# Centring the output weight, putting the last quad's projection products in the score ring, and reordering the start of the feed-forward

## What was changed

W_O is centred once over its output dimension (`centre_wo`, on VectorE in the first quad), so that each row of the projection has mean zero and `x1` needs only a multiply and an add: `make_x1` moves from GpSimd (three passes over 128x512) to VectorE (four of 128x128), as does the normalisation of `xn2`. GpSimd keeps the inverse roots. In the last quad the transposes and projections of tiles 0 to 2 take units of the score ring in turn with the halves, and ScalarE copies them out (`POSTS`, `LAST_SLOT`, `slot_free`). `attnT` gets two buffers. The input of the feed-forward for tile 1 is made in the last quad; ScalarE makes all of `xTh`. The flag that chooses the feed-forward's branch is loaded at step (3, 10) of the last quad. In the first segment the last two weighings and the last tile's transpose stand behind the gating, and tile 3's projection is in segment 0. `FFN_PLAN` stays as it is.

```diff
+POSTS = {(1, 6): ("turn", 0), (2, 0): ("project", 0), (2, 6): ("turn", 1), (2, 8): ("project", 1), (3, 6): ("turn", 2), (3, 8): ("project", 2)}
+UNITS = []
+for _s, (_t, _nth, _, _) in enumerate(STEPS):
+    UNITS += [("half", 2 * _s), ("half", 2 * _s + 1)] + ([POSTS[_t, _nth]] if (_t, _nth) in POSTS else [])
+LAST_SLOT = {unit: n % SLOTS for n, unit in enumerate(UNITS)}
+LAST_USER = {unit: UNITS[n - SLOTS] if n >= SLOTS else ("half", SLOT_USED[n] - 1) for n, unit in enumerate(UNITS)}
...
-LN2_ORDER = [("att", 0), ("ffn", 0), ("att", 1), ("att", 2), ("ffn", 1), ("att", 3), ("ffn", 2), ("ffn", 3)]
+LN2_ORDER = [(what, t) for t in range(NT) for what in ("att", "ffn")]
...
-        attnT = sb("attnT", [128, TILE])
+        attnT = sb("attnT", [128, 2, TILE])
...
-        B_MID = [7, 6, 6, 7]
-        B_FLAG, B_XT, B_YT = 6, 6, 7
+        B_MID = 7
+        B_FLAG, B_XT, B_YT = 7, 6, 7
...
             def root(what):
...
-            def make_x1(t):
-                y, blocks = yb[:, t % 2, :, :], slice(NB * t, NB * (t + 1))
-                pool.wait_ge(rstd_ready, LN2_NTH["att", t] + 1)
-                normalised_add(x1[:, blocks, :], x_sb[:, blocks, :], y, y, LN2_SLOT["att", t], t, x1_ready)
-            def make_xn2(t):
-                what = ("ffn", t)
+            for what in LN2_ORDER[:5]:
                 root(what)
-                slot, y, src = LN2_SLOT[what], xn2[:, t % 2, :, :], x1[:, NB * t:NB * (t + 1), :]
-                pool.wait_ge(rstd_ready, LN2_NTH[what] + 1)
-                wait(pool, t2_done, t - 1)
-                pool.tensor_tensor(y, src, mv[:, slot, :, 0:1].to_broadcast([128, NB, D]), ALU.subtract).then_inc(xn2_sub, 1)
-                pool.wait_ge(xn2_sub, t + 1)
-                pool.tensor_tensor(y, y, rstd[:, slot, :].unsqueeze(2).to_broadcast([128, NB, D]), ALU.mult).then_inc(xn2_ready, 1)
-            root(("att", 0))
-            make_x1(0)
-            make_xn2(0)
-            root(("att", 1))
-            make_x1(1)
-            root(("att", 2))
-            make_x1(2)
             pool.sem_inc(o_ready, 1)
-            between = {(-1, 3): [(make_xn2, 1), (root, ("att", 3)), (make_x1, 3), (root, ("ffn", 2)), (root, ("ffn", 3))]}
+            between = {(-1, 3): [(root, ("ffn", 2))], (0, 1): [(root, ("att", 3))], (0, 2): [(root, ("ffn", 3))]}
             def gpsimd_segment(t, kind, prev):
...
-                    normalised_add(o, o, o_y[:], o_y[:], 0, t + (NT - 1), o_ready)
+                    normalised_add(o, o, o_y[:], o_y[:], 0, t - 1, o_ready)
...
                     if stage == "up":
...
+            def copy_attnT(t, bank):
+                act.wait_ge(at_done, t + 1)
+                wait(act, wo_done, t - 1)
+                act.activation(attnT[:, t % 2, :], ps[:, bank, :], ACT.Copy).then_inc(attnT_ready, 1)
+            def copy_y(t, bank):
+                act.wait_ge(wo_done, t + 1)
+                wait(act, x1_ready, t - 1)
+                act.activation(yb[:, t % 2, :, :].rearrange("p n d -> p (n d)"), ps[:, bank, :], ACT.Copy).then_inc(y_copied, 1)
+            def ffn_input_hi(t):
+                act.wait_ge(t2_done, t + 1)
+                act.activation(xTh[:, t * TILE:(t + 1) * TILE], ps[:, B_XT, :], ACT.Copy).then_inc(xTh_ready, 1)
+            scalar_extra = {(3, 5): [(ffn_input_hi, 0)], (3, 10): [(ffn_input_hi, 1)]}
             def exps(q, s):
...
+                in_last = isinstance(q, int) and q == NQ - 1
...
                 for half in range(2):
...
-                    slot = 2 * SLOT[h]
+                    slot = 2 * (LAST_SLOT["half", h] if in_last else SLOT[h])
                     act.activation(p_sb[:, s % PBUF, 2 * half:2 * half + 2, c0:], ps[:, slot:slot + 2, c0:],
                                    ACT.Exp, scale=SCALE).then_inc(exp_done, 1)
+                if in_last and (t, nth) in POSTS:
+                    what, tile = POSTS[t, nth]
+                    {"turn": copy_attnT, "project": copy_y}[what](tile, 2 * LAST_SLOT[what, tile])
+                if in_last:
+                    run(scalar_extra, (t, nth))
...
             def evacuate_last():
...
-            def ffn_input_hi(t):
-                act.wait_ge(t2_done, t + 1)
-                act.activation(xTh[:, t * TILE:(t + 1) * TILE], ps[:, B_XT, :], ACT.Copy).then_inc(xTh_ready, 1)
-            def copy_attnT(t):
-                act.wait_ge(at_done, t + 1)
-                act.wait_ge(wo_done, t)
-                act.activation(attnT[:], ps[:, B_MID[t], :], ACT.Copy).then_inc(attnT_ready, 1)
             def gated_hi(m):
...
-                (-1, "gate", 1): [(gated_hi, 0)], (-1, "gate", 2): [(evacuate_last,), (gated_hi, 1)],
-                (-1, "gate", 3): [(gated_hi, 2), (copy_attnT, NT - 1), (gated_hi, 3)], (0, "h1", 1): [(ffn_input_hi, 1)]}
+                (-1, "gate", 1): [(gated_hi, 0)], (-1, "gate", 2): [(gated_hi, 1)],
+                (-1, "gate", 3): [(gated_hi, 2), (gated_hi, 3), (evacuate_last,)],
+                (0, "h1", 2): [(copy_attnT, NT - 1, B_MID)], (0, "h2", 0): [(ffn_input_hi, 2)], (0, "h2", 2): [(ffn_input_hi, 3)]}
...
             def scalar_segment(t, kind, prev):
...
-            def copy_attnT(t):
-                dve.wait_ge(at_done, t + 1)
-                wait(dve, wo_done, t)
-                dve.tensor_copy(attnT[:], ps[:, B_MID[t], :]).then_inc(attnT_ready, 1)
-            def take_y(t):
-                dve.wait_ge(wo_done, t + 1)
-                wait(dve, x1_ready, t - 1)
-                dve.tensor_copy(yb[:, t % 2, :, :].rearrange("p n d -> p (n d)"), ps[:, B_MID[t], :]).then_inc(y_copied, 1)
+            def centre_wo():
+                dve.bn_stats(wo_stat[:], wo_sb[:]).then_inc(wo_stats, 1)
+                dve.wait_ge(wo_stats, 1)
+                dve.bn_aggr(wo_mv[:], wo_stat[:]).then_inc(wo_stats, 1)
+                dve.wait_ge(wo_stats, 2)
+                dve.tensor_scalar(wo_c[:], wo_sb[:], wo_mv[:, 0:1], None, ALU.subtract).then_inc(wo_ready, 1)
+            def projected(t, n):
+                return ps[:, B_MID, n * D:(n + 1) * D] if t == NT - 1 else yb[:, t % 2, n, :]
             def stats_att(t):
-                dve.wait_ge(y_copied, t + 1)
-                stats(lambda n: yb[:, t % 2, n, :], LN2_NTH["att", t], LN2_SLOT["att", t])
+                dve.wait_ge(*((wo_done, NT) if t == NT - 1 else (y_copied, t + 1)))
+                stats(lambda n: projected(t, n), LN2_NTH["att", t], LN2_SLOT["att", t])
+            def make_x1(t):
+                dve.wait_ge(rstd_ready, LN2_NTH["att", t] + 1)
+                for n in range(NB):
+                    i = dve.scalar_tensor_tensor(x1[:, NB * t + n, :], projected(t, n),
+                                                 rstd[:, LN2_SLOT["att", t], n:n + 1], x_sb[:, NB * t + n, :], ALU.mult, ALU.add)
+                i.then_inc(x1_ready, 1)
             def stats_ffn(t):
...
             def ffn_input(t):
...
-                dve.wait_ge(t2_done, t + 1)
-                if t != 1:
-                    dve.tensor_copy(xTh[:, cols], ps[:, B_XT, :]).then_inc(xTh_ready, 1)
...
-                (1, 3): [(all_lo,)], (1, 4): [(any_lo,)], (1, 6): [(copy_flag,)], (2, 4): [(copy_attnT, 0)], (2, 6): [(take_y, 0)],
-(3, 0): [(stats_att, 0)], (3, 4): [(copy_attnT, 1)], (3, 5): [(stats_ffn, 0)],(3, 6): [(take_y, 1)], (3, 7): [(stats_att, 1)], (3, 9): [(ffn_input, 0)], (3, 11): [(copy_attnT, 2)],(3, 13): [(take_y, 2)], (3, 14): [(stats_att, 2)]}
+                (1, 3): [(all_lo,)], (1, 4): [(any_lo,)],
+                (2, 2): [(stats_att, 0)], (2, 4): [(make_x1, 0)], (2, 6): [(copy_flag,), (stats_ffn, 0)], (2, 8): [(norm_ffn, 0)], (2, 11): [(stats_att, 1)],
+                (3, 1): [(make_x1, 1)], (3, 4): [(stats_ffn, 1)], (3, 6): [(ffn_input, 0)], (3, 7): [(norm_ffn, 1)],
+                (3, 11): [(ffn_input, 1)], (3, 12): [(stats_att, 2)], (3, 14): [(make_x1, 2)]}
             def vector_step(q, s):
...
+                if prev and s == 1:
+                    centre_wo()
...
-                (-1, "up", 2): [(normalise, NQ - 1, NT - 1)], (-1, "up", 3): [(stats_ffn, 1)], (-1, "h1", 0): [(take_y, 3), (stats_att, 3)],
-                (0, "h1", 1): [(ffn_input, 1)], (0, "h1", 2): [(stats_ffn, 2)], (0, "h1", 3): [(stats_ffn, 3)], (0, "up", 1): [(norm_ffn, 2)],
-                (0, "h2", 2): [(ffn_input, 2)], (0, "h2", 3): [(norm_ffn, 3)], (0, "down", 0): [(ffn_input, 3)]}
+                (-1, "up", 3): [(stats_ffn, 2)], (-1, "h1", 0): [(normalise, NQ - 1, NT - 1)],
+                (0, "h1", 1): [(norm_ffn, 2)], (0, "up", 1): [(stats_att, 3)], (0, "h2", 0): [(ffn_input, 2), (make_x1, 3)],
+                (0, "up", 2): [(stats_ffn, 3)], (0, "h2", 1): [(norm_ffn, 3)], (0, "h2", 3): [(ffn_input, 3)]}
             def output_stats(t):
...
-            dve.wait_ge(ln_mul, 2 * NT)
+            dve.wait_ge(ln_mul, NT)
...
+            def slot_free(*unit):
+                what, n = LAST_USER[unit]
+                if what == "half":
```

(63 more changed lines are left out.)

## The program it belongs to

```python
ln(x) = (x - mean(x)) / sqrt(var(x) + 1e-5)          # no weights
# attention: 16 heads, 8 content and 4 rotary dimensions, low-rank q and kv
attn = softmax(causal(clip(Q @ K.T, -80, 80)) / sqrt(12)) @ V      # Q, K, V from ln(x)
x = x + ln(attn @ W_O)                                # W_O 128x128
# feed-forward: ternary weights with a scale for each output
h = silu(ln(x) @ w1 * s1) * (ln(x) @ w2 * s2)         # 128 -> 512
h = gelu(h @ h1 * sh1);  h = gelu(h @ h2 * sh2)       # 512 -> 512, erf gelu
x = x + ln(h @ w3 * s3)                               # 512 -> 128
```

## Where the time went without the edit

| | us |
|---|---|
| median of 3 runs | 440.43 |
| profiled execution, its own time | 438.41 |
| its span in the profile | 436.6 |
| TensorE matmul busy | 388.0 (89%) |
| VectorE busy | 356.5 (82%) |
| ScalarE busy | 329.8 (76%) |
| GpSimd busy | 148.5 (34%) |

### Its profile

How to read it: one execution, slowest core, us unless ns; L and a number is a source line. 1 busy time by engine, 2 the same in 40 slices (tenths; PEclk the granted TensorE clock), 3 DMA queues, 4 the chain that set the end, 5 groups by cost and what they waited for, 6 DMA issues and landing times. The chain is left out here.

```text
span 436.6 us, 8088 instructions
## 1 busy us (share of the span) xinstructions
PE 388.0 (89%) x2554; PEld 173.1 (40%) x2554; DVE 356.5 (82%) x791; ACT 329.8 (76%) x436; POOL 148.5 (34%) x180
## 2 busy tenths in 40 slices
PE   4997999999999999999998999978868899999980
PEld 2762332223322222332322333222326667777760
DVE  5897987889987889987889988899756897959533
ACT  2366999998999999899999898967545645555550
POOL 4177113235210144410153400046157641818230
PEclk9996999999999999999999999999888999999995
DMA  5167296954510121410112200000000000000000
GB/s 145 34 190 205 76 303 191 285 175 133 140 36 0 36 72 36 108 36 0 36 47 62 72 2 0 2 2 2 0 3 0 2 1 2 24 1 24 2 24 24
DMA packets 18822, 27.62 MB, mean 63 GB/s; under 512 B 4420, under 2 KB 10052, under 8 KB 18788
## 3 DMA queue, kind: packets, MB, share of 16 engines
q0 software_dynamic: 7472, 15.48, 13.3%
q1 hardware_dynamic: 11324, 11.81, 9.3%
HBM read 19.93 MB, written 7.34 MB: 62 GB/s over the span
## 5 line engine op out<-in xcount | busy, mean ns | idle before, releaser
L605 ACT ACTIVATE p_sb<-ps 128x1024 f32<-128x1024 f32 (+3 forms) x320 | 258.0, 924 | 27.0 <-PE ps L1020 26.2
L779 DVE TENSOR_SCALAR p_sb<-p_sb 128x1024 f32<-128x1024 f32 x192 | 135.9, 724 | 24.5 <-ACT p_sb L605 23.6
L1039 PE MATMUL ps<-p_sb,v_quad 128*9 128x512 f32 (+3 forms) x1280 | 150.5, 543 | 5.6 <-DVE p_sb L779 5.4
L1020 PE MATMUL ps<-q_st,k_st 48*128 48x512 f32 (+3 forms) x640 | 123.1, 437 | 12.1 <-ACT p_sb L605 10.1
L1020 PEld LDWEIGHTS ps<-q_st,k_st 48*128 48x128 f32 x640 | 53.9, 186 | 130.4 <-ACT p_sb L605 119.3
L456 POOL DMA_DIRECT2D k_st<-k_parts x64 | 41.4, 657 | 56.3 <-PE ps L1020 49.0
L783 DVE SCALAR_TENSOR_TENSOR p_sb<-p_sb,msk 128x256 f32<-128x256 f32 x128 | 55.4, 443 | 5.1 <-ACT p_sb L605 4.7
L442 POOL TENSOR_TENSOR rstd<-var_eps,neg_half 128x4 f32<-128x4 f32 x14 | 17.5, 1251 | 102.5 <-DVE var_eps L681 102.4
L660 ACT ACTIVATE gf<-ps,sc_sb 128x512 f32<-128x512 f32 x32 | 22.0, 688 | 36.1 <-PE ps L1115 36.1
L448 POOL DMA_DIRECT2D q_st<-q_parts x32 | 20.6, 673 | 70.4 <-PE ps L1020 56.5
L786 DVE TENSOR_SCALAR p_sb<-p_sb 128x768 f32<-128x768 f32 (+2 forms) x96 | 40.7, 424 | 0.0
(11 more groups left out here) (116 smaller groups left out, 387.0 us busy)
## 6 DMA issues: line engine op xcount, KB each, us to landing
k_st<-k_parts POOLq DMA_DIRECT2D x64, 96.0 KB, 2.6
q_st<-q_parts POOLq DMA_DIRECT2D x32, 192.0 KB, 3.6
q_parts<-part SPq DMA_DIRECT2D x32, 64.0 KB
k_parts<-part SPq DMA_DIRECT2D x32, 64.0 KB
w_hi<-in_h POOLq DMA_DIRECT2D x1, 2048.0 KB, 13.7
w_all<-in_h SPq DMA_DIRECT2D x1, 2048.0 KB, 16.6
x_sb<-in_x SPq DMA_DIRECT2D x4, 256.0 KB, 4.0
q_parts<-part SPq DMA_DIRECT2D x32, 32.0 KB
```

The costliest lines, as they stand in the source:

```text
L605: act.activation(p_sb[:, s % PBUF, 2 * half:2 * half + 2, c0:], ps[:, slot:slot + 2, c0:], ACT.Exp, scale=SCALE).then_inc(exp_done, 1)
L779: i = dve.tensor_scalar(p, p, LO, HI, ALU.max, ALU.min)
L1020: i = pe.matmul(ps[:, 2 * SLOT[h] + j, c0:], k_st[rows, kb // NB, key:key + 128], q_st[rows, t, half * TILE + c0:(half + 1) * TILE], start ...
L1039: i = pe.matmul(ps[32 * j:32 * j + VW, B_ACC + t % 2, c0:], v_quad[:, kb, j, :], p_sb[:, s % PBUF, 2 * (j % 2) + j // 2, c0:], start=(nth ...
```

## A guess before measuring

In the last quad ScalarE was to become the limit with TensorE, which goes through the path in order. Gains of 5, 1.5, 3 and 1 sum to 10.5 us, all on the path, giving 430 us, range 424 to 438.

## Timing with the edit

Change in run time: -0.73%.

| | before | after |
|---|---|---|
| median, us | 439.36 (13 runs) | 436.43 (13 runs) |
| profiled execution, its own time | 438.41 | 436.2 |
| its span in the profile | 436.6 | 434.4 |
| TensorE matmul busy | 388.0 | 385.6 |
| VectorE busy | 356.5 | 348.2 |

The ratio of after to before is 0.9927, with a 95% interval of 0.99 to 0.9954. The kernel is faster by 0.7%, about 3 us, where 10.5 was forecast.

What follows compares the result with a forecast made beforehand.

Steps and rivals of the forecast that it cites:

- 1 back: Segment 0 of the feed-forward, 27.9 us: part of tile 1's work leaves, tile 3's comes in, so 1 us gained.
- the strongest way to the other side: Last quad and segment 0: ring-slot stalls and root waits, about 1.5 us at ten places, 445 us; over 1% slower: 0.08.
- 5 of 12: Last quad of attention: about 12 us too much; copies off VectorE and long passes off GpSimd take back 5.
- 1.5 of 2.70: Before the feed-forward's first product: the earlier flag load takes perhaps 1.5 us of the 2.70.
- 3 back: First segment of the feed-forward: 15.1 us becomes an estimated 12 with nothing between its gates, so 3 us gained.
- The later segments: Feed-forward after segment 0, to the end: claimed to stay as they were, no gain.

## Looking back

### Why the forecast of 430 us was wrong

The forecast was 430 us, a gain of 10.5 us in four terms: 5 in the last quad, 1.5 from an earlier load of the flag, 3 in the first segment of the feed-forward and 1 in segment 0. In the profile these came to 2.2, -0.2, 4.2 and -3.6 us. The gain was 3 us (436.43 against 439.36 us), in the direction forecast and less than a third of its size. The step that failed worst is the one for segment 0, where 1 us was to be gained and 3.6 were lost.

**Main cause.** Over half of what the change won was given back in segment 0 of the feed-forward. From the start of the last quad up to that segment the changed kernel gained 6.2 us in the profile; segment 0 took 31.4 us instead of 27.9. TensorE goes through its instructions in order, and the change put the transpose of tile 3's `xn2` (its turn) behind the third of the four h2 products, where the kernel before had it behind the segment's last product. There it stood for 7.09 us, with the last h2 product held behind it. `xn2` was late as VectorE had to go through the rest of that tile's chain (`x1`, statistics, normalisation), all of it now VectorE's, between the gating of the next tile: VectorE was busy for 9.27 of 10 us from 340 to 350. VectorE's own rows of the changed kernel at the end of that chain:

```profile
349.90 0.43 DVE L935 CAST g0h<-uf 128x512 fp32r<-128x512 f32 x1
350.25 0.68 DVE L939 TENSOR_TENSOR g2l<-gf,g2h 128x512 fp32r<-128x512 f32 x1
350.85 2.05 DVE L691 TENSOR_SCALAR xn<-x,mv,rstd 128x128 f32<-128x128 f32 x4
```

With nothing changed but that turn and the two copies behind it, put back behind the segment's last product, the segment took 27.4 us and the kernel 431.02 us, a ratio of 0.9823 to the kernel before where the changed kernel has 0.9927. The turn's place is what cost 4 to 5 us: 4.1 in the segment, 4.6 by these ratios. VectorE's load alone leaves less: a wait of 2.8 us on the product that needs `g0l`, which GpSimd makes from VectorE's cast.

**Segment 0, "1 back".** Segment 0 was to take 1 us less, as part of tile 1's work leaves it and tile 3's comes in. Only the amount of that work was weighed. That tile 3's work comes in with a new deadline, at a place in TensorE's order, was not followed to the place where it is waited for. As the strongest way to the other side the prediction named ring slots held by the projection, and VectorE's waits for GpSimd's roots, at some 1.5 us each. TensorE's waits for score slots from 240 on were 2.7 us against 1.6 before; in segment 0 the one wait for a root was 0.30 us, and the loss was a single wait of TensorE for VectorE.

**The last quad, "5 of 12".** The prediction read an excess of 12 us in the last quad over the pace of the others and took back 5, as copies leave VectorE and its clips keep their speed. In the profile the quad, from the transpose at its start to the last weighing ahead of the feed-forward, went from 72.7 to 70.6 us, 2.2 us less. The mechanism was right. The mean clip went from 814 to 690 ns, and TensorE's waits for full-width clips, 4.8 us before the change, came to 0.3. Before the change the slow clips stood beside GpSimd's passes, which ran from 284.80 to 288.96, and a clip away from them was fast:

```profile
284.94 5.17 DVE L779 TENSOR_SCALAR p_sb<-p_sb 128x1024 f32<-128x1024 f32 x4
...
292.91 0.69 DVE L779 TENSOR_SCALAR p_sb<-p_sb 128x1024 f32<-128x1024 f32 x1 [0.36 <-ACT p_sb L605]
```

The Trainium skill, "SBUF — State Buffer", section "Who interferes with whom", says that VectorE in its two-port modes and GpSimd hold a shared pair of ports in turn, each for a whole instruction; the clips agree with that, and so does the normalisation above, 2.05 us beside a GpSimd pass and 1.11 us elsewhere. What the term left out is a new wait that the change made: the flag's product now waits for the normalisation of tile 1, 1.31 us. With that product three steps later the quad took 68.0 us, 4.7 less than before the change and near the 5 forecast; the kernel took 434.34 us. The wait itself is 1.0 us of the shortfall, since two executions with the same last quad and the same wait took 69.0 us; the other 1.5 us is a lower granted clock, 0.83 for some 10 us behind that wait in the changed kernel's profile, which is chance as far as these runs tell. Of the quad's excess (13.1 us: 72.7 against 59.6 in an ordinary one) much is work that the change keeps: TensorE's transposes and projections, about 6 us, and the copies, now on ScalarE. TensorE's part of it is not what binds alone: with three quarters of that part for tiles 0 to 2 left out, 4.1 us of its time, the feed-forward began only 1.0 us earlier at an equal clock. What holds it then was not tried.

**The load of the flag, "1.5 of 2.70".** An earlier load was to shorten the wait ahead of the feed-forward's first product. Nothing came of it. The load went some ten microseconds ahead, and the gap was 2.88 us instead of 2.70. The cause is the branch on the flag and not the load: with the branch left out and the load kept, the gap was 1.1 us, a wait for ScalarE, and the kernel took 434.39 us. By the Trainium skill, "Runtime: NRT & Kernel Launch", section "Instruction fetch mechanics", a taken branch to code outside what has been fetched waits until it is fetched; the run agrees so far as it shows that the gap goes with the branch, and does not show the fetch itself.

**The first segment, "3 back".** Taking attention's last work out from between the gating products was to save 3 us. The mechanism was right and the size short: 15.1 to 10.9 us, 4.2 us. With attention's tail put back between the gates it took 15.5 us, and the kernel 440.58 us. The later segments stayed as they were, as forecast: 74.0 us from segment 1 to the end in both kernels.

### What to carry to other kernels

Before moving a task on an in-order engine, follow what feeds it to the last instruction on the other engines, and put its time beside that of the place where it will be waited for; a late place costs nothing as long as its user is later still. A small wait that a change puts in an engine's order, as the flag's product here, is worth looking for too: it took back 1.0 us, and more in a profile where the clock fell behind it. An engine's excess over its steady pace is not all idle time: take the added work out first, for every engine near its limit, and count only the waits. A gap marked "issue" next to a load and a branch can belong to one of them alone, and a build without the one tells which.

### What the runs showed of the hardware

- A branch of TensorE whose taken side lies behind the other, full form of the feed-forward left 2.6 to 2.9 us without a matmul, whether the flag was loaded just ahead of it or some ten microseconds earlier. Without the branch 1.1 us were left, for another wait.
- Four clips of 128x1024 beside GpSimd's passes over 128x512 took 5.17 us, 1.29 each, and one away from them 0.69.
- TensorE's granted clock fell after its waits, and not each time: behind the same wait of 1.3 us it was 0.83 from 270 to 280 in two of five profiles and 1.00 in three. Between four of them with the same code there, the last quad was 70.6 us twice and 69.0 us twice. Around and behind the wait of 7.09 us it was 0.71 from 350 to 360.
